# Another order of one window's work on five engines in a delta-rule attention kernel

**Profile.** How to read it: one execution, slowest core, us unless ns; L and a number is a source line. 1 busy time by engine, 2 the same in 40 slices (tenths; PEclk the granted TensorE clock), 3 DMA queues, 4 the chain that set the end, 5 groups by cost and what they waited for, 6 DMA issues and landing times. The chain is left out here.

```text
span 2176.1 us, 80551 instructions
## 1 busy us (share of the span) xinstructions
PE 1541.9 (71%) x37666; PEld 1055.1 (48%) x37666; DVE 1156.3 (53%) x2691; ACT 613.9 (28%) x902; POOL 436.3 (20%) x390
## 2 busy tenths in 40 slices
PE   4556767777777866866966776663239999999950
PEld 2244445445445544545645544552226666666640
DVE  1363573774674666556557377353753344334237
ACT  1322323413413413413423342211012223332213
POOL 1010120220120121111112022010014333333226
PEclk9867767887977987976977887656559999999985
DMA  3111001211111112111021120021032444433146
GB/s 73 29 25 41 4 22 44 68 36 44 43 61 44 43 42 63 43 42 47 24 78 29 37 64 20 4 82 63 0 102 65 91 114 112 118 75 80 20 104 224
DMA packets 114209, 126.36 MB, mean 58 GB/s; under 512 B 21588, under 2 KB 105300, under 8 KB 113876
## 3 DMA queue, kind: packets, MB, share of 16 engines
q1 hardware_dynamic: 93268, 96.03, 15.1%
q0 software_dynamic: 12288, 16.79, 4.7%
q10 hardware_dynamic: 8320, 8.39, 1.2%
HBM read 77.93 MB, written 43.25 MB: 56 GB/s over the span
## 5 line engine op out<-in xcount | busy, mean ns | idle before, releaser
L325 POOL TENSOR_TENSOR GST<-ST_bd,eGC 128x256 f32<-128x256 f32 x128 | 83.4, 654 | 853.5 <-DVE ST_bd L674 853.4
L659 DVE SCALAR_TENSOR_TENSOR V2T<-chain,parmask,VT_bd 128x128 f32<-128x128 f32 x256 | 76.1, 338 | 307.8 <-PE chain L943 307.0
L1776 PE MATMUL e_pO<-w,hT 128*128 128x256 f32 x1024 | 224.3, 380 | 6.2 <-ACT hT L1594 6.2
L1765 PE MATMUL e_pH<-yT,w 128*128 128x512 f32 x512 | 225.2, 598 | 0.9 <-ACT yT L1581 0.9
L1776 PEld LDWEIGHTS e_pO<-w,hT 128*128 128x128 f32 x1024 | 193.4, 190 | 38.5 <-ACT hT L1594 12.8
L1695 DVE TENSOR_TENSOR O<-e_pO,b 128x256 f32<-128x256 f32 x64 | 27.1, 423 | 274.1 <-PE e_pO L1776 274.1
L943 PE MATMUL chain<-MV,S_bd 32*32 32x32 f32 x8192 | 118.6, 208 | 74.2 <-issue 73.8
L1017 PE MATMUL pp<-xnT,w_sb 128*128 128x512 f32 x256 | 152.2, 727 | 4.0 <-DVE K_rows L687 4.0
L1765 PEld LDWEIGHTS e_pH<-yT,w 128*128 128x128 f32 x512 | 97.6, 192 | 118.3 <-issue 116.7
L1555 POOL DMA_INDIRECT acc_scr<-O,idx x64 | 110.9, 1733 | 214.7 <-DVE O L1697 210.4
L943 PE MATMUL chain<-M,V_bd 32*32 32x32 f32 x8192 | 115.2, 205 | 50.9 <-issue 50.6
(11 more groups left out here) (194 smaller groups left out, 2638.8 us busy)
## 6 DMA issues: line engine op xcount, KB each, us to landing
X<-in_x SPq DMA_DIRECT2D x16, 1024.0 KB, 7.9
RB<-g_scr SPq DMA_DIRECT2D x16, 512.0 KB
R<-g_scr SPq DMA_DIRECT2D x16, 512.0 KB
x_scr<-A SPq DMA_DIRECT2D x8, 1024.0 KB, 5.4
acc_scr<-XF SPq DMA_DIRECT2D x8, 1024.0 KB, 4.5
xf_scr<-XF SPq DMA_DIRECT2D x8, 1024.0 KB, 8.6
w<-in_fc1T SPq DMA_DIRECT2D x8, 1024.0 KB, 5.0
w<-in_fc2T SPq DMA_DIRECT2D x8, 1024.0 KB, 7.5
```

The costliest lines, as they stand in the source:

```text
L325: nc.gpsimd.tensor_tensor(GST[:, f].rearrange("p b m i -> p b (m i)"), ST_bd[:, f].rearrange("p b m i -> p b (m i)"), over_cols(fb(eGC[w % ...
L659: last = stt(V2T[:, f, :, m, :], step_bank(f, c)[:, :, 1, :], parmask[:, m:m + 1], fb(VT_bd[:, m])[:, f * B:(f + 1) * B, c, :], ALU.mult, ...
L1765: last = mm(pH[n % NPH][:], w1[i][:, k, c * P:(c + 1) * P], yT[i][:, k, z * 512:(z + 1) * 512], start=k == 0, stop=k == KD - 1)
L1776: last = mm(pO[n % 3][:, 0:D], hT[:, c, t * P:(t + 1) * P], w2[i][:, c, :], start=c == 0, stop=c == FC - 1)
```

**Starting point.**

- time of the kernel before, median of 3 runs: 2176.75 us (2168.94 to 2180.66)
- time of the profiled execution: 2177.86 us
- span of the profiled execution: 2176.1 us
- mean granted TensorE clock: 0.806 of full speed
- PE busy (matmul): 1541.9 us, 71%
- PEld busy (weight load): 1055.1 us, 48%
- DVE (VectorE) busy: 1156.3 us, 53%
- ACT (ScalarE) busy: 613.9 us, 28%
- POOL (GpSimd) busy: 436.3 us, 20%

**Reference program.**

```python
x = x + _layernorm(_L0_attn_ref(_layernorm(x), Wqkv, Wg, bg, Wb, bb, Wout))
x = x + _layernorm(_L0_ffn_ref(_layernorm(x), gate_w, gamma, beta, fc1s, b1s, fc2s, b2s))
# x is (8, 1024, 256) f32. The attention has 16 heads of 16; q and k are normalized,
# alpha and beta are sigmoids of x @ Wg.T + bg and x @ Wb.T + bb; per batch and head:
def step(S, inp):
    q_t, k_t, v_t, a_t, b_t = inp
    Sk = einsum('bhij,bhj->bhi', S, k_t)
    S = a * (S - b * Sk[..., :, None] * k_t[..., None, :]) + b * v_t[..., :, None] * k_t[..., None, :]
    return S, einsum('bhij,bhj->bhi', S, q_t)
# the feed-forward is 8 experts; each takes its 1024 best tokens, layernorm, 256 -> 1024 -> gelu -> 256
```

**Modification.** Each engine's `turn` lists the same calls in another order. Before, the chain's eight steps were spread evenly over the turn, with the substitution (`inverses`) beside steps 6 and 7. After, steps 0 to 3 stand with the keys, queries, norms and output projection, the chunk products and values of the next window stand between step 3 and step 4, and steps 4 to 7 follow closely with the substitution between them; its first part now stands behind `values(w, 4)` where it stood behind `values(w, 6)`. The transposes `back` of the solved matrices stand between the last predictions and the last changes of the chain, where they stood after it. Both moments and the norm of the projected output stand together between `values(w, 1)` and `states(w, 1)` on VectorE. `decayed_moving(v, 1)` is the last call of the turn. A few waits are added that the order needs. GpSimd's turn and the transfers' order change to match; the transfers are written as small functions. ScalarE's turn is reordered in the same manner and is left out here, as are parts of TensorE's.

```diff
--- before.py
+++ after.py
@@ -479,6 +505,9 @@
                                      ).then_inc(s["lt_sb"], 1)
 
             def take_x(u, k):
+                if k == 0:
+                    wait(act, "v_ps", u * 2)
+                    wait(act, "g_ps", u)
                 wait(act, "xnT_ps", u * 2 + k + 1)
                 nc.scalar.activation(halves(xnT[:, k, :]), PP[0][:], ACT.Copy).then_inc(s["xnT_sb"], 1)
 
@@ -506,6 +535,7 @@
                 last.then_inc(s["v_sb"], 1)
 
             def decays(v):
+                wait(act, "kp_sub", v + 1)
                 nc.scalar.activation(R1[:], R1[:], ACT.Exp, scale=-1.0).then_inc(s["eg"], 1)
                 wait(act, "eg", v + 1)
                 wait(act, "gst", (v - 1) * 2 * CW)
@@ -513,101 +543,90 @@
...
@@ -775,6 +794,7 @@
 
                 wait(dve, "kk_ps", v * 8 + 8)
                 wait(dve, "tb_ps", v * 2 + 2)
+                wait(dve, "tq_sb", v + 1)
                 for m in range(2):
                     dst, src = inverse_part(m, 1, slice(1, CW))
                     last = ts(dst, src, parmask[:, m:m + 1], None, ALU.mult)
@@ -814,121 +834,107 @@
 
             def turn(w, prev, cur, nxt, nxt2):
                 p, v, u = w - 1, w + 1, w + 2
-
                 if prev:
                     sum_outputs(p, slice(CW - 1, CW))
                 if cur:
+                    other_inverses(w)
                     values(w, 0)
+                    states(w, 0)
                 if nxt:
                     own(v)
-                if cur:
-                    other_inverses(w)
-                    states(w, 0)
-
+                    clamp_squares(v, 0)
+                    decay_differences(v)
                 if cur:
                     values(w, 1)
-                if nxt:
-                    clamp_squares(v, 0)
+                if prev:
+                    projected_moments(p)
+                    projected_norm(p)
+                if nxt:
+                    norm_kq(v, 0)
+                    leave_out_later(v)
+                    clamp_squares(v, 1)
+                if prev:
+                    residual_moments(p)
                 if cur:
                     states(w, 1)
                 if nxt:
-                    decay_differences(v)
-                    norm_kq(v, 0)
-
+                    norm_kq(v, 1)
                 if cur:
                     values(w, 2)
-                if prev:
-                    projected_moments(p)
-                if nxt:
-                    clamp_squares(v, 1)
+                if nxt:
+                    weigh_keys(v, 0)
+                    clamp_squares(v, 2)
                 if cur:
                     states(w, 2)
                 if nxt:
-                    leave_out_later(v)
-                if prev:
-                    projected_norm(p)
-                if nxt:
-                    norm_kq(v, 1)
-
+                    norm_kq(v, 2)
+                if nxt2:
+                    first_moments(u)
                 if cur:
                     values(w, 3)
                 if nxt:
-                    clamp_squares(v, 2)
-                    weigh_keys(v, 0)
-                if cur:
-                    states(w, 3)
-                if nxt:
-                    norm_kq(v, 2)
+                    chunk_product(v, 0)
+                    chunk_product(v, 1)
+                if prev:
+                    normed_again(p, u)
+                if nxt:
+                    clamp_squares(v, 3)
                     weigh_keys(v, 1)
-                    chunk_product(v, 0)
-                if prev:
-                    residual_moments(p)
-
-                if cur:
-                    values(w, 4)
-                if nxt:
-                    clamp_squares(v, 3)
-                    chunk_product(v, 1)
+                    chunk_product(v, 2)
                     norm_kq(v, 3)
-                if cur:
-                    states(w, 4)
-                if nxt:
-                    chunk_product(v, 2)
-                if prev:
-                    normed_again(p, u)
-                if nxt:
                     rows_of_k(v, 0)
                     chunk_product(v, 3)
+                if cur:
+                    states(w, 3)
+                if nxt:
+                    chunk_product(v, 4)
+                    rows_of_k(v, 1)
                     weigh_values(v, 0)
-                    chunk_product(v, 4)
+                    rows_of_k(v, 2)
+                    chunk_product(v, 5)
                     decayed_moving(v, 0)
-
-                if cur:
-                    values(w, 5)
-                if nxt:
-                    rows_of_k(v, 1)
-                    chunk_product(v, 5)
-                if cur:
-                    states(w, 5)
-                if nxt2:
-                    first_moments(u)
-                if nxt:
+                    chunk_product(v, 6)
                     weigh_values(v, 1)
-                    chunk_product(v, 6)
-                    rows_of_k(v, 2)
                     chunk_product(v, 7)
-                    decayed_moving(v, 1)
-                    rows_of_k(v, 3)
-
-                if cur:
-                    values(w, 6)
                 if nxt2:
                     first_norm(u)
                 if nxt:
+                    rows_of_k(v, 3)
+                if cur:
+                    values(w, 4)
+                if nxt:
                     inverses(v, (1, 2, 3, 4))
                 if cur:
+                    states(w, 4)
+                if nxt:
+                    inverses(v, (5, 6, 7))
+                if cur:
+                    values(w, 5)
+                if nxt:
+                    inverses(v, (8, 9))
+                if cur:
+                    states(w, 5)
+                if nxt:
+                    inverses(v, (10,))
+                if cur:
+                    values(w, 6)
+                if nxt:
+                    inverses(v, (11, 12))
+                if cur:
                     states(w, 6)
                 if nxt:
-                    inverses(v, (5, 6, 7))
-
-                if cur:
-                    values(w, 7)
-                if nxt:
-                    inverses(v, (8, 9))
-                if cur:
-                    states(w, 7)
-                if nxt:
-                    inverses(v, (10,))
+                    inverses(v, (13, 14))
                 if nxt2:
                     cap_gates(u)
-                if nxt:
-                    inverses(v, (11, 12))
+                if cur:
+                    values(w, 7)
                 if nxt2:
                     cumulate(u)
-                if nxt:
-                    inverses(v, (13, 14))
                 if cur:
                     sum_outputs(w, slice(0, CW - 1))
+                    states(w, 7)
+                if nxt:
+                    decayed_moving(v, 1)
 
             turns(turn)
 
@@ -959,6 +965,7 @@
                     wait(pe, "gkq", w * 2 + f + 1)
                 if c == 1:
                     wait(pe, "op_cp", w * 4 - 2)
+                    wait(pe, "own_sb", min(w + 2, NW))
                 if c == 2:
                     wait(pe, "op_cp", w * 4)
                 wait(pe, "ot_sb", n - 3)
@@ -1011,6 +1018,7 @@
                     if j == 0:
                         wait(pe, "tq_sb", v)
                         wait(pe, "ta_sb", v)
+                        wait(pe, "g_e", v + 1)
                     else:
                         wait(pe, "ss_cl", v * 4 + j)
                 for k in range(KD):
@@ -1156,152 +1164,151 @@
...
+                if cur:
                     predictions(w, 0, 1)
                 if nxt:
-                    own_decays(v)
-                if prev:
-                    out_project(p, 0)
+                    keys_queries(v, 0, 0)
+                    keys_queries(v, 0, 1)
                 if cur:
                     changes(w, 0, 0)
                     changes(w, 0, 1)
+                if nxt:
+                    own_decays(v)
+                    sums_of_squares(v, 0)
+                if cur:
+                    through_inverse(w, 1)
                 if prev:
                     out_project(p, 1)
                 if cur:
-                    through_inverse(w, 1)
-                if nxt:
-                    keys_queries(v, 0, 0)
-                if cur:
                     through_inverse(w, 2)
-                if nxt:
-                    keys_queries(v, 0, 1)
-
+                if prev:
+                    out_project(p, 2)
                 if cur:
...
+                    out_project(p, 3)
+                if cur:
+                    through_inverse(w, 3)
+                if nxt:
+                    keys_queries(v, 1, 0)
+                if cur:
+                    through_inverse(w, 4)
+                if nxt:
+                    keys_queries(v, 1, 1)
                 if cur:
                     changes(w, 1, 0)
+                    through_inverse(w, 5)
+                if nxt:
+                    sums_of_squares(v, 1)
```

(134 more changed lines are left out.)

153 lines of the change are left out of this document (61 added, 92 removed).

**Predicted.** No engine is full; the order of work sets the 172 us turn. Gains of 12.4 us over seven turns give 87 us; a bit under a third lost leaves 62: 2115 us, 8 in 10 between 2060 and 2182.

**Outcome.** Change in run time: -6.7%.

| | before | after |
|---|---|---|
| time, median (4 runs each) | 2172.85 us (2161.63 to 2180.66) | 2027.87 us (2017.99 to 2044.48) |
| ratio to before | | 0.9331, 95% interval 0.9301 to 0.9361 |
| time of the profiled execution | 2177.86 us | 2044.48 us |
| span of the profiled execution | 2176.1 us | 2042.7 us |
| granted clock, mean | 0.806 | 0.819 |

The kernel became 145 us faster. Both engines' busy time stayed within 6 us of what it was, so what went is idle time. The profiled execution of after is the slowest of its four, so its trace shows 133.4 of the 145 us. A kernel with the same seven turns, run later with only its first turn changed, was traced in its fastest execution, 2022.07 us: there the turns took 152.2 us on average where this trace has 156.9. So differences of a few us a turn between two traces prove nothing.

What follows compares the result with a forecast made beforehand.

Steps and rivals of the forecast that it cites:

- The 7.97 us of idle time at the turn's end go: At the turn's end, PE's 7.97 us wait for the substitution's last result vanishes, with solved matrices ready before step 7.
- The work at the end runs at a better clock, 4.4 us a turn: In the turn's last 33 us at clock 0.61, 17.68 us of PE work would take 13.3 us, 4.4 less.
- The middle loses the chain's work that filled PE's waits and gives a third back: Between steps 3 and 4, chunk products and values lose filler work; a bit under a third of 87 us goes.
- The rival, that step 1 would hold up the turn: First half of turn: step 1's states wait behind moments and norm; about 16 us a turn lost, 2200 us; slower 0.15.

Runs made afterwards that it cites:

- the old tail: Changed kernel with steps 4 and 5 put back, plus everything behind the lower transposes in the order of before: 2128.96 us, ratio 0.9825.

**Why the prediction was right or wrong.**

The prediction was 2115 us, with a range down to 2060; measured were 2027.87. The direction was right, and the gain was more than twice as large as forecast. Below, a turn is the work between two marks; a mark is the start of PE's first product with the solved matrices, which the substitution on VectorE gives. The front stretch of a turn runs from the mark to the first instruction of the substitution, the rear stretch from there to the next mark. Sums of waits are over the seven turns of the trace. What a part costs is told by ratios to the kernel before on the same chip, times 2173 us; each has an uncertainty of some 10 us.

**The main cause.** The gain comes from the order behind step 3 of the chain. With that taken back and steps 0 to 3 left new, the kernel took 2161.4 us, a ratio of 0.9983 to the kernel before; with steps 0 to 3 old and the rest new it took 2024.66. Two moves carry most of it. First, steps 4 and 5 of the chain left the path ahead of the substitution: putting only these back raised the ratio from 0.9331 to 0.9599, 58 us of 2173. Second, the gates no longer stand inside the substitution's end: putting them back beside step 7, with the last four steps of the substitution around them, raised it to 0.9624, 64 us. Put back one upon another, steps 4 and 5 take the ratio from 0.9331 to 0.9599, the old tail with the gates to 0.9825, the old middle to 0.9983. The first two are 107 us together against 122 one by one, which the noise allows to be the same.

**"The 7.97 us of idle time at the turn's end go": right in size, wrong in what does it.** PE's wait for the solved matrices fell from 55.8 us in seven turns to 9.5. The prediction gave the credit to the earlier start and to transposing inside the last step. With the transposes alone put back behind the chain, the kernel took 2032.63 us, next to 2027.87, and the wait did not come back. With the gates put back beside step 7, it was 7.97 us again in the turn looked at and 52.9 in all, although the substitution still began beside step 4. What held the last four substitution steps was an operation ahead of them in VectorE's stream that waited for ScalarE, and ScalarE for gates that PE made only after the chain's last step. The trace of before shows two such waits of VectorE, 2.32 us at the cap of the gates and 2.15 us at their cumulation (timelines of DVE, then of ACT):

```profile
840.44 0.42 DVE L793 TENSOR_SCALAR G<-G 64x512 f32<-64x512 f32 x1 [2.32 <-ACT G L489]
844.99 0.68 DVE L785 TENSOR_TENSOR_SCAN G<-restart,G 64x256 f32<-64x256 f32 x1 [2.15 <-ACT G L495]
```

```profile
839.39 1.02 ACT L489 ACTIVATE G<-pp 64x512 f32<-64x512 f32 x1 [2.60 <-PE pp L992]
840.22 4.22 ACT L503 ACTIVATE VT_bd<-A,nparmask 128x1024 f32<-128x1024 f32 x4
844.35 0.61 ACT L495 ACTIVATE G<-G 64x512 f32<-64x512 f32 x1
```

The first wait is for PE's late gates. The second is for ScalarE's logarithm of them (L495), which stood behind 4.22 us of copies of the next window's values (VT_bd) in ScalarE's own stream. No run took the copies and the gates apart, nor the gates and the place of the last four substitution steps.

**"The work at the end runs at a better clock, 4.4 us a turn": too large.** The granted clock of the turns rose from 0.79 to 0.81, and PE's busy time in them fell by 8.0 us in all, not by 31. The rear stretches did run faster, at 0.55 to 0.71 before and 0.58 to 0.87 after, but the front stretches, with three to five times as much of PE's work, stayed where they were, at 0.77 to 0.86 and 0.80 to 0.85. The 33 us at 0.61 were also not the turn's end alone: with the mark at 851.82 us, 16 of them (852 to 868 us) belong to the next turn.

**"The middle loses the chain's work that filled PE's waits and gives a third back": this step failed, with the wrong sign.** The forecast set 25 us of loss against a gain of 87. Instead the front stretch became 18.5 us a turn shorter, 137.4 to 118.9, and the rear only 3.6 us longer, 34.4 to 38.0. The two chain steps in the middle were not filler but load: with both put back the front stretch grew by 15.2 us and the rear shrank by 6.3. That each step costs there as a round trip from PE to VectorE and back, in streams that also carry the next window's products, is my reading: PE waited 32.8 us for VectorE's states where it had waited 7.6, but with one step put back it already waited 31.6. Beside the substitution the same steps are cheap, as PE had little to do there: it was busy 23.5 of 35.5 us in one turn's rear stretch before, and 32.2 of 38.1 after. One step put back took 2059.25 us and both 2099.67; by the ratios, 0.9417 and 0.9599, one cost 19 us of the 58 of both. The two steps are not all of the middle: PE's waits for LPK, the last chunk products, and for xnT, the next input (25.9 and 21.6 us before, 6.4 and too small to be listed after) stayed at 12 us or less with the steps and the old tail put back, and came to 15.3 and 18.2 only with the old middle too.

**The first window was left out of the sum.** The prediction counted seven turns with a chain. The turn that prepares the first window has none, and its mark came 25.8 us earlier, 157.3 to 131.5. With this turn's compute in the old order the mark stood at 145.9: 14.4 us belong to the order of the operations, the other 11.4 to what else is new there, as it seems the decays that are now transferred ahead of the betas (their first use moved from 63.7 us to 55.0 in that run). The transfer order by itself was not tried.

**The rival, that step 1 would hold up the turn** by the moments and norms now gathered on VectorE ahead of its states, did not happen: the new order of steps 0 to 3 neither costs nor brings anything beyond the noise, 2024.66 us with the old one.

In sum: 104.4 us from the turns instead of 62, 25.8 from the first window, 3.3 behind. That is 133.4 before rounding, in a profiled execution that was the slowest of four; the medians lie 145 us apart.

The Trainium skill, "TensorE: Matmul & The Clock Gate", section "Step-by-step: what each phase is for", says that matmuls stay in program order and that only weight loads are pulled ahead. The traces agree: in the run with the gates put back, PE stood idle from 942.0 to 950.0 us before the transposes, while the first half of the next chain's predictions, whose states were written by 939.5 us, stood behind them in its stream.

**What stays open.** The middle of the old order (rows, values and decays on VectorE ahead of the substitution) holds the last part, 0.9825 to 0.9983, and is not taken apart. The second multiplication by the decays put early alone gave 2042.48 us, 14.6 more, or 22 by the ratio (0.9433); of that the trace shows 7 us, as a longer wait for VectorE's states. How the two moves of the main cause share with what was moved beside them stays open as said above.

**What to carry to other kernels.**

Ask of each long serial piece on one engine which other engine is idle beside it, and put the serial round trips of another chain there rather than spreading them evenly: steps that cost about 8 us each ahead of the substitution cost about 3 beside it (15.2 and 6.3 us for two, from one trace of each kernel). Look inside a critical sequence for an operation of another task that waits for a third engine, since in one stream it holds back ready work; here a cap of 0.4 us that waited for the gates held the solve. When you predict a reorder, price the turns without steady state too, and let a range be wide where the sign of a term was only argued.

**What the runs showed of the hardware that I had not expected.**

PE stood idle for 180.6 us in the seven turns before without a wait that the profile names ("issue"), in pieces of up to 8.7 us and mostly amid streams of 32x32 matmuls. After, it was 177.1 us: this idle time is larger than all named waits left (51.5 us), and the new order did not touch it. In the run with steps 0 to 3 in the old order it was 132.5 us, with turns of 152.6 us.

It also spreads the times of one and the same order. The run with only its first turn put back has the seven turns of the changed kernel; its trace, taken at another time, has them 33.1 us shorter (1065.1 against 1098.2). Of that, 20.6 us are less of this idle time (156.5 against 177.1), 11.5 us are PE's busy time (857.0 against 868.6, at a clock of 0.82 instead of 0.81), and only 1.8 us are named waits. No run tested what causes it.
